# Edge messages of a graph network: more source rows fetched by SyncE and ScalarE, with byte offsets and in another order

## What was changed

A tile is fetched by rows in every fourth chunk instead of every fifth. SyncE issues 48 of its rows and ScalarE 80. VectorE multiplies the indices by the row size once, at the start, and a row is then addressed by its byte offset; the registers for the next 16 rows are loaded right after the row before them. ScalarE issues two rows ahead of its sigmoid and the others behind it. The projections of own rows (`own_products`) and the updates of nodes stand at other places in the order of TensorE, ScalarE and VectorE, and the degrees have a step of their own. In the last two halves the order of TensorE and VectorE is changed.

```diff
-SPAN = 5
+SPAN = 4
-ENGINE_ROWS = P // 2
+SP_ROWS, ACT_ROWS = 48, P - 48
+ROW_BYTES = 2 * D * 4
+AHEAD = 2
-UPDATE_AT = {2 * settled(g) + 2: g for g in range(len(GROUPS) - 1)}
+UPDATE_AT = {2 * settled(g) + 4: g for g in range(len(GROUPS) - 1)}
+SETTLED = {settled(g): g for g in range(len(GROUPS) - 1)}
...
+    src_bytes = src_table.bitcast(u8).rearrange("n b -> (n b)")
...
+            dve.wait_ge(direct_idx_in, 16)
+            nc.vector.tensor_scalar(direct_at[0:DIRECTS * P // 64, :], direct_idx[0:DIRECTS * P // 64, :], float(ROW_BYTES),
+                                    None, ALU.mult).then_inc(direct_up, 1)
...
-        u_p, degree_p = mp[1], fixed[:, 2 * WINDOW:2 * WINDOW + QUAD * SPARE]
+        u_p, degree_p = mp[1], sp_[:, 2 * WINDOW:2 * WINDOW + QUAD * SPARE]
...
+        def places(kind, j, r, at):
+            if j < DIRECTS:
+                _, at[:] = nc.values_load_multi_w_load_instructions(
+                    direct_at[2 * j + r // 64:2 * j + r // 64 + 1, r % 64:r % 64 + 16], engines=(kind,), min_val=0,
+                    max_val=(N - 1) * ROW_BYTES, skip_runtime_bounds_check_because="indices of rows of x")
+
-        def fetch_rows(eng, kind, row0, j, rows, nodes):
+        def fetch_rows(eng, kind, row0, share, j, rows, at):
             if rows.start == 0 and j >= 2:
                 eng.wait_ge(z_sum, 2 * direct_chunk(j - 2) + 2)
             for r in range(row0 + rows.start, row0 + rows.stop):
-                if r % 16 == 0:
-                    _, nodes[:] = nc.values_load_multi_w_load_instructions(
-                        direct_idx[2 * j + r // 64:2 * j + r // 64 + 1, r % 64:r % 64 + 16], engines=(kind,), min_val=0,
-                        max_val=N - 1, skip_runtime_bounds_check_because="indices of rows of x")
-                eng.dma_start(direct[j % 2][r:r + 1, :], src_table[ds(nodes[r % 16], 1), :]) \
+                eng.dma_start(direct[j % 2][r:r + 1, :].bitcast(u8), src_bytes[ds(at[r % 16], ROW_BYTES)].unsqueeze(0)) \
                     .then_inc(direct_in[j % 8], 16)
+                if r % 16 == 15:
+                    last = r + 1 == row0 + share
+                    places(kind, j + 1 if last else j, row0 if last else r + 1, at)
...
-                    def some_rows(p, part):
-                        j, step = p // (2 * SPAN), 2 * (p % (2 * SPAN)) + part
+                    def some_rows(p, ahead):
+                        j, rows = p // (2 * SPAN), direct_share(ACT_ROWS, p % (2 * SPAN), 2 * SPAN)
                         if j < DIRECTS:
-                            fetch_rows(act, mybir.EngineType.Activation, ENGINE_ROWS, j, direct_share(step, 4 * SPAN),
-                                       nodes)
+                            fetch_rows(act, mybir.EngineType.Activation, SP_ROWS, ACT_ROWS, j,
+                                       rows[:AHEAD] if ahead else rows[AHEAD:], at)
...
                     for p in range(HALVES):
                         if p > 0:
                             transposed(p - 1)
+                        some_rows(p, True)
+                        sigmoids(p)
                         if p - 1 in OWN_LATE:
                             own_rows(act, OWN_LATE[p - 1], p % 2)
-                        some_rows(p, 0)
-                        sigmoids(p)
                         if p - 1 in UPDATE_AT:
                             update_act(act, UPDATE_AT[p - 1])
-                        some_rows(p, 1)
+                        some_rows(p, False)
...
-                            if p - 1 in UPDATE_AT:
-                                shares(dve, UPDATE_AT[p - 1])
                             if c + 1 < CHUNKS:
                                 hot_cols(c + 1)
                             if p - 1 in UPDATE_AT:
                                 update_sum(dve, UPDATE_AT[p - 1])
+                            if c - 1 in SETTLED:
+                                shares(dve, SETTLED[c - 1])
...
-                        if p > 0:
+                        if 0 < p < HALVES - 2:
                             gate(p - 1)
                         a_mul(p)
...
                     p = HALVES - 1
+                    gate(p - 2)
                     z_add(p)
+                    a_mul(p)
                     gate(p - 1)
-                    a_mul(p)
...
                     for p in range(HALVES):
                         transposes(p)
+                        if p in OWN_LATE:
+                            pe.wait_ge(msg_done, p)
+                            own_products(OWN_LATE[p], 1 - p % 2)
+                        if p in UPDATE_AT:
+                            pe.wait_ge(msg_done, p)
+                            update_pe(pe, UPDATE_AT[p])
+                        if p == HALVES - 3:
+                            z_products(p + 2)
                         if p > 0:
                             add_messages(p - 1)
                         w2_products(p)
-                        if p + 2 < HALVES:
+                        if p < HALVES - 3:
                             z_products(p + 2)
-                        if p in OWN_LATE:
-                            own_products(OWN_LATE[p], 1 - p % 2)
-                        if p in UPDATE_AT:
-                            pe.wait_ge(sums_done, settled(UPDATE_AT[p]))
-                            pe.wait_ge(count_done, half_of(p)[0] + 1)
-                            pe.wait_ge(msg_done, p)
-                            update_pe(pe, UPDATE_AT[p])
```

More of the change, by code:

```diff
@@ L102, in rows_gathered, with direct_share @@
                     if half_of(k)[0] % RING == c % RING and half_of(k)[1] == h and k <= p)
-def direct_share(step, steps):
-    return range(ENGINE_ROWS * step // steps, ENGINE_ROWS * (step + 1) // steps)
+def direct_share(share, step, steps):
+    return range(share * step // steps, share * (step + 1) // steps)
 def gnn_program(nc, x, src_cols, src_direct, dst_rows, dst_cols, dst_first, e_ch, w_z, w_sq, biases, out):
     fp32, bf16, i32, u16 = mybir.dt.float32, mybir.dt.bfloat16, mybir.dt.int32, mybir.dt.uint16
+    u8 = mybir.dt.uint8
     ALU = mybir.AluOpType
@@ L184, in gnn_program @@
         direct_idx = sb("direct_idx", [P, 64], i32)
+        direct_at = sb("direct_at", [P, 64], i32)
         direct = [sb(f"direct{k}", [P, 2 * D]) for k in range(2)]
@@ L207, in gnn_program @@
         direct_idx_in = sem("direct_idx_in")
+        direct_up = sem("direct_up")
         pool_chain = sem("pool_chain")
@@ L615, in group_tiles, with degrees_pe @@
             return a[:, t0:t0 + n, :].rearrange("p t d -> p (t d)")
-        def update_pe(pe, g):
+        def degrees_pe(pe, g):
             if g > 0:
@@ L624, in update_pe @@
             last.then_inc(degree_T, 1)
+        def update_pe(pe, g):
             if g > 0:
@@ L711, in windowed @@
                     all_stored(sp, src_stored)
-                    nodes = []
+                    at = []
+                    places(mybir.EngineType.SP, 0, 0, at)
                     for c in range(CHUNKS):
@@ L723, in windowed @@
                         if 0 <= j < DIRECTS:
-                            fetch_rows(sp, mybir.EngineType.SP, 0, j, direct_share(step, SPAN), nodes)
+                            fetch_rows(sp, mybir.EngineType.SP, 0, SP_ROWS, j, direct_share(SP_ROWS, step, SPAN), at)
                         if 2 * c - 6 in UPDATE_AT:
@@ L749, in _ @@
                 sp.wait_ge(based, 2)
-                sp.wait_ge(direct_idx_in, 16)
+                sp.wait_ge(direct_up, 1)
                 branches(sp, general, windowed)
@@ L810, in sigmoids @@
                             .then_inc(sig_done, 1)
-                    def some_rows(p, part):
-                        j, step = p // (2 * SPAN), 2 * (p % (2 * SPAN)) + part
+                    def some_rows(p, ahead):
+                        j, rows = p // (2 * SPAN), direct_share(ACT_ROWS, p % (2 * SPAN), 2 * SPAN)
                         if j < DIRECTS:
-                            fetch_rows(act, mybir.EngineType.Activation, ENGINE_ROWS, j, direct_share(step, 4 * SPAN),
-                                       nodes)
-                    act.wait_ge(direct_idx_in, 16)
-                    nodes = []
+                            fetch_rows(act, mybir.EngineType.Activation, SP_ROWS, ACT_ROWS, j,
+                                       rows[:AHEAD] if ahead else rows[AHEAD:], at)
+                    act.wait_ge(direct_up, 1)
+                    at = []
+                    places(mybir.EngineType.Activation, 0, SP_ROWS, at)
                     for p in range(HALVES):
@@ L1046, in add_messages @@
                                 pe.wait_ge(sums_done, c)
+                            if c in SETTLED:
+                                degrees_pe(pe, SETTLED[c])
                         for i, t in enumerate(half_tiles(p)):
@@ L1063, in windowed @@
                         w2_products(p)
-                        if p + 2 < HALVES:
+                        if p < HALVES - 3:
                             z_products(p + 2)
```

(9 more changed lines are left out.)

## What the kernel has to compute

```python
h = maximum(layernorm(x), 0)
msg_in = concatenate([h[src], h[dst], e], axis=-1)
messages = (silu(msg_in @ w1 + b1) @ w2 + b2) * sigmoid(msg_in @ wg + bg)
agg = segment_sum(messages, dst) / maximum(deg, 1)[:, None]
x + silu(concatenate([h, agg], axis=-1) @ wu + bu)
```

## Baseline

| | |
|---|---|
| median of three runs | 1987.24 us (1985.22 to 1991.46) |
| profiled execution | 1990.24 us, span 1988.3 us |
| TensorE, matmul | 1826.3 us busy (92%) |
| VectorE | 1547.9 us (78%) |
| GpSimd | 1446.4 us (73%), nearly all of it 1525 gathers |
| ScalarE | 677.2 us (34%) |
| mean granted clock of TensorE | 0.971 |

### One profiled run, no edit

The page is one execution under the profiler, slowest core; times in us unless marked ns, Lnnn a source line. Parts: engine busy times, 40 slices in busy tenths (PEclk is TensorE's granted clock), DMA queues, the critical chain, the costliest instruction groups (busy, mean ns, idle before and its releaser), DMA issues.

```text
span 1988.3 us, 49027 instructions
## 1 busy us (share of the span) xinstructions
PE 1826.3 (92%) x12257; PEld 1647.0 (83%) x12257; DVE 1547.9 (78%) x2475; ACT 677.2 (34%) x845; POOL 1446.4 (73%) x1539
## 2 busy tenths in 40 slices
PE   7899999999998899998999999998998999999997
PEld 6688888888887788888888888887887887888886
DVE  7588878877776688887887887887877886887786
ACT  4333333333332333333333333333332333333332
POOL 0677777777777777777777777777777777777774
PEclk9899999999998999999999999999999999999999
DMA  9766666666666566666666766666666666666664
GB/s 260 244 168 180 173 166 181 173 169 172 168 166 161 155 168 172 178 177 164 182 171 169 182 171 168 185 170 164 178 173 163 177 178 167 166 177 170 171 170 106
DMA packets 157572, 345.60 MB, mean 174 GB/s; under 512 B 39686, under 2 KB 83012, under 8 KB 157284
## 3 DMA queue, kind: packets, MB, share of 16 engines
q0 software_dynamic: 73200, 199.98, 38.3%
q1 hardware_dynamic: 77892, 139.15, 25.7%
q10 hardware_dynamic: 6192, 3.29, 0.7%
HBM read 326.26 MB, written 16.00 MB: 172 GB/s over the span
## 4 chain that ended last, share of the span: by engine, by line
PE 50%; POOL 16%; issue 9%; DVE 8%; ACTq 6%; ACT 5%; DMA 4%; SPq 1%; POOLq 0%; DVEq 0%
PE zp L1013 19%; POOL gath L757 16%; PE mp L1036 10%; PE sum_p L1048 9%; PE mp L1028 6%; ACTq L684 5%; ACT sig L809 4%; PE mp L472 3%; DVE acts L899 3%; DMA gath<-src_table,idx 3%; DVE zp L886 2%; ACTq L681 2%; ACT aT L801 1%; PE sum_p L1052 1%; PE zp L478 1%
## 5 line engine op out<-in xcount | busy, mean ns | idle before, releaser
L757 POOL DMA_INDIRECT gath<-src_table,idx x1525 | 1443.9, 947 | 519.9 <-issue 447.7
L1013 PE MATMUL zp<-rhs,lhs 128*128 128x256 f32 x3126 | 752.0, 384 | 5.3 <-DMA rhs<-dst_table 5.3
L1013 PEld LDWEIGHTS zp<-rhs,lhs 128*128 128x128 f32 x3126 | 575.9, 194 | 68.7 <-DMA rhs<-dst_table 5.5
L809 ACT ACTIVATE sig<-zp 128x1024 f32<-128x1024 f32 x391 | 400.1, 1023 | 449.4 <-issue 233.6
L886 DVE TENSOR_TENSOR zp<-zp,gath 128x1024 f32<-128x1024 f32 (+1 forms) x391 | 471.1, 1205 | 98.2 <-PE zp L1013 64.7
L801 ACT COPY aT<-mp 128x512 f32<-128x512 f32 x391 | 228.7, 585 | 734.6 <-PE mp L1028 729.3
L1036 PEld LDWEIGHTS mp<-w_square,aT 128*128 128x128 f32 x3126 | 429.0, 199 | 11.1
L1036 PE MATMUL mp<-w_square,aT 128*128 128x128 f32 x3126 | 427.7, 282 | 0.0
L1048 PE MATMUL sum_p<-hot,msgs 128*128 128x64 f32 x3126 | 402.6, 273 | 0.7 <-DVE msgs L909 0.7
L1048 PEld LDWEIGHTS sum_p<-hot,msgs 128*128 128x128 f32 x3126 | 390.3, 196 | 0.8 <-DVE msgs L909 0.8
L1028 PE MATMUL mp<-ident,acts 128*128 128x128 f32 x1563 | 249.3, 283 | 130.9 <-DVE acts L899 130.5
(11 more groups left out here) (91 smaller groups left out, 350.3 us busy)
## 6 DMA issues: line engine op xcount, KB each, us to landing
lhs<-in_dst_rows SPq DMA_DIRECT2D x196, 256.0 KB
lhs<-in_e_ch SPq DMA_DIRECT2D x196, 256.0 KB
direct<-src_table ACTq DMA_DIRECT2D x2432, 1.0 KB
direct<-src_table SPq DMA_DIRECT2D x2432, 1.0 KB
gath<-src_table,idx POOLq DMA_INDIRECT x1525
rhs<-dst_table SPq DMA_DIRECT2D x196, 64.0 KB
src_table<-gath SPq DMA_DIRECT2D x12, 512.0 KB, 3.7
dst_table<-sig SPq DMA_DIRECT2D x6, 512.0 KB, 5.1
```

The source lines that it names most:

```text
L757: return pool.indirect_dma_start(out=to, out_offset=None, in_=table[:, :], in_offset=bass.IndirectOffsetOnAxis(ap=index, axis=0))
L809: nc.scalar.activation(flat(sig[p % 2])[:, 0:w], zp[p % 2][:, 0:w], ACT.Sigmoid) \
L1013: last = nc.tensor.matmul(zp[b][:, i * 2 * D:(i + 1) * 2 * D], lhs[c % 2][:, t * P:(t + 1) * P], rhs[c % 2][:, :], start=(i % 2 == 0), sto ...
```

## Expected

The prediction took GpSimd's gathers, 1.25 us each, to bound the edge stage: 1987.2 - 12.5 (ten gathers fewer) - 5 (buffer waits) - 1.2 (new order at the end) = 1968.5 us, forecast as 1969 us, range 1957 to 1981.

## On the chip

The kernel needs nearly the same time, 0.39% less.

The changed kernel takes 1981.74 us (median, 1979.04 to 1984.22), the kernel before in the same session 1987.88 us (1985.22 to 1995.01): ratio 0.9961, 95% interval 0.995 to 0.9972. It is faster, by 6.1 us in the medians, about a third of the 18 us that were forecast (1969 us).

The account below looks back on a forecast made before the run.

Parts of the forecast that it names:

- Ten fewer gathers: GpSimd, edge stage: 48 tiles fetched by rows instead of 38 save 10 gathers of 1.25 us, 12.5 us off the path.
- lie beside the sigmoid, VectorE's product and the transposes: ScalarE, each half of 4.84 us: its 10 rows, 3.4 us or less, overlap with other work, eight behind the sigmoid, two ahead.
- GpSimd's few waits: GpSimd, whole kernel: beyond issue it waited only 18.0 and 3.0 us for a ring buffer, so gathers bound the edge stage.
- The strongest way to the other side: ScalarE: rows cost as before without overlap, 5.0 us a half, more than its gathers; about 2030 us; slower given 0.06.
- The price of a row: ScalarE: 0.34 us a row, 3.4 us for a half's 10 rows, less without the scaling of the index.
- The small terms: Gains beside the saved gathers: 5 us from GpSimd's waits for buffers and 1.2 us at the kernel's end.
- waits for ring buffers: GpSimd: rows no longer delay the sigmoid, so perhaps a quarter of 21 us waited for buffers falls away, 5 us.
- not 1.2: Kernel's end: the last product no longer waits behind a gate after the sigmoid; the new order gives back 1.2 us.

## Afterwards

### Why the prediction was wrong

**What set the time: register loads on ScalarE.** Ten fewer gathers freed GpSimd as planned, but the halves of the edge stage then ran at the pace of ScalarE's queue, and that gave much of the gain back. Each 16 rows need a load of 16 row registers; it takes 1.34 us, stands in ScalarE's queue between the sigmoid and the copy of the transposed tile, and nothing behind it in the queue starts meanwhile. There are 240 such loads. A half with one took 5.17 us, one without 4.24, the mean 4.82. With the loads made once, and just as many rows (the same 16 again and again, so with other sums), the kernel took 1974.18 us; with 64 rows on each engine, so 192 loads and 8 rows a half instead of 10, 1973.72 us; the changed kernel took 1981.74 us. In the two others VectorE waited for gathers 219 and 210 times, in the changed kernel not once.

The mean of 4.82 us is not above the 4.84 us in which a half's gathers come, so it does not by itself make the kernel late. The halves start some 30 us behind the gathers, and to gain from gathers that end earlier they have to catch up. In the two others they did, to 4 us by the 60th half; in the changed kernel they were 24 us behind there and 12 us when the gathers were done. That is 6 us (by ratios to the kernel before) to 8 us (by the times) of the 13 that were missing.

**Right: a gather costs 1.25 us, and ten fewer are worth some 12 us where gathers set the pace** (10 to 11 us were measured). With a tile of every fifth chunk and the rest of the change the kernel took 1984.96 us, 11 us more than with every fourth chunk and 64 rows on each engine; the last gather started 12.1 us later.

**The step that failed: the rows that ScalarE issues "lie beside the sigmoid, VectorE's product and the transposes".** The prediction let ScalarE's work cost nothing. It counted the rows of a half, 10 at 0.34 us or less, against 4.84 us, and left the register loads out of the sum, though they had been there before the change too (152 of them). Rows alone do fit; with a load among them they end after the transposes, and the copy, which TensorE waits for, comes after both. It also compared averages: a half without a load cannot make up for one with it, since its copy waits for the transposes on TensorE, and it takes 4.24 us.

The prediction also took from GpSimd's few waits that the gathers bound the edge stage. That GpSimd never waits says that it runs freely, not that anyone waits for it: in the kernel before, VectorE waited for gathers only 25 times, 27.9 us in all, and never before 1200 us. The strongest way to the other side was that the rows do not overlap with ScalarE's work, 5.0 us in every half and about 2030 us. It named the right queue with the wrong content: the rows overlapped, the loads for the most part did not, and the halves took 5.17 or 4.24 us on average: 0.93 us more for a load of 1.34.

**The price of a row.** It was taken as a third of 1.02 us for three rows in the kernel before. That bracket holds two full steps and one last DMA of 0.24 us, so the step was (1.02 - 0.24) / 2 = 0.39 us. With the offset ready made it is 0.32 us. So the 10 rows of a half cost 3.2 us, just under the 3.4 us of the prediction, but from a start that was misread. Without the rest of the change, a tile in every fourth chunk would have been a loss: the kernel before with that one part took 2161.05 us.

**The small terms.** Of 21 us of waits for ring buffers a quarter, 5 us, was expected back. Most of the 21 us was no delay: these are 58 waits, and 0.3 us stands before every gather. Four pauses were really longer, by 4.0 us in all, and in the changed kernel none was. Some gathers themselves ran long, which cost 2.0 us before and 3.1 us after; together about 3 us came back. From the end of the last add to the store at the end it was 11.2 us and is 10.4 us: 0.8 us came back, not 1.2. Both together are of the size of the 4 us (2 to 6) by which the kernel with all of the change but the ten tiles beat the kernel before (ratio 0.998).

**The sum as measured**, by ratios to the kernel before: all but the ten tiles 0.9980; the ten tiles too, without ScalarE's loads, 0.9929; with the loads, 0.9961. Of 1988 us that is 4.0 us gained (forecast 6.2), 10.1 us gained (forecast 12.5) and 6.4 us lost (forecast nothing).

The Trainium skill lists a register load (`TENSOR_LOAD`) at about 1.3 us, on the page "Runtime: NRT & Kernel Launch", section "The ~15µs preamble/postamble breakdown", there for registers that the runtime loads from HBM at launch. The loads here are of another kind, 16 words from SBUF in a kernel's midst, and took nearly the same: 1335 ns in the median. The floor of about 600 ns that "DMA: Bandwidth & Descriptors" of the Trainium skill gives for such loads under "Latency and other measured facts" is not reached in the changed kernel: the shortest on ScalarE took 1038 ns.

### What to carry to other kernels

When DMA issues are moved to an engine that also computes, add up its queue, not its busy time: each issue, each register operation, and above all each load of registers, in the half where they fall. An engine at 34% busy set the pace here. A stage that starts behind its source has to run faster than the source to profit from it: 4.82 us against 4.84 was too little. And look who waits for the data that the relieved engine makes: if nobody does any more, the bound has moved, and the next gain is elsewhere.

### What the runs showed of the hardware

A load of 16 registers holds ScalarE's queue for 1.34 us in the median, about as long as four row DMAs with their register moves (0.32 us each); it was issued ahead of its use, and that hid nothing from what stands behind it in the queue.

TensorE's granted clock rose, though nothing in the change aims at that: 0.97 and 0.98 before, 1.00 after (windows of 500 us: start and length, busy us of each engine with instructions, granted clock, DMA share, GB/s; the first two lines are of the kernel before).

```profile
500.00:1000.00 500.00, 458.07 (x3103) 415.76 (x3102) 384.45 (x589) 167.00 (x210) 375.02 (x397) 0.97 0.64 169
1000.00:1500.00 500.00, 468.64 (x3207) 423.45 (x3206) 402.24 (x617) 171.41 (x214) 378.33 (x400) 0.98 0.66 173
```

```profile
500.00:1000.00 500.00, 462.63 (x3193) 417.82 (x3192) 394.93 (x609) 171.25 (x216) 378.13 (x400) 1.00 0.66 173
1000.00:1500.00 500.00, 458.80 (x3155) 413.79 (x3153) 395.78 (x609) 168.91 (x211) 378.13 (x400) 1.00 0.66 173
```

Before, TensorE stood idle for VectorE's products 130.5 us in all and up to 4.6 us at a time, and in some stretches behind such waits it ran at 1.2 GHz: from 1220 to 1233 us the granted clock was 0.74, and there, after a wait of 2.61 us, four transposes took 1.11 us instead of 0.60.

```profile
1226.40 1.11 PE L1028 MATMUL mp<-ident,acts 128*128 128x128 f32 x4 [2.61 <-DVE acts L899]
```

After, its most frequent wait, for the copy, was as long in all, 136.7 us, but never over 1.1 us at a time, and from 110 us to 1950 us it stayed at 2.4 GHz (granted clock 1.00). The higher clock is not what decides the time here: the two fastest variants ran at a mean clock of 0.991 and 0.985, the changed kernel, 8 us slower, at 0.996.
